# The carry between groups of sorted edges: added by DVE on the way out of PSUM instead of by PE

### Which function is being tuned?

```python
x = _layernorm(x + _L0_gnn_ref(x, edge_index, edge_attr_64, ...))   # not touched
x = _layernorm(x + _L1_gnn_ref(x, edge_index, L1_gnn_W))            # segment_sum over src, scaled by degree, @ W.T
x = _layernorm(x + _L2_gnn_ref(x, L2_gnn_W, L2_gnn_b, src, dst))    # segment_sum(x[src], dst) @ W.T + b
x = _layernorm(x + _L3_gnn_ref(x, edge_index, L3_gnn_W))            # softmax over edges of a node, weighted segment_sum
# dst is sorted and lies mostly at low nodes: dst = 100000 * uniform**2
```

### What was edited?

The carry row on PE and ACT goes. DVE compares the last key of the window before on all 128 partitions, and takes the transposed sums out of PSUM with one instruction that multiplies these matches by the last column of the sums before (a scalar for each partition) and adds the sums. DVE's comparison runs a window in front of that. In the second sum of convolutions the edge statistics run three windows in front instead of one.

```diff
...
     SPAN = CW * P
     BLOCK = [sum((4 - k) * P for k in range(n)) for n in range(5)]
     TRI = BLOCK[4]
-    ROOM = 2 * TRI + 7 * SPAN + 2 * D
+    ROOM = 2 * TRI + 7 * SPAN
 
     def __init__(self, nc, g, sc, tag, table, WT, side, rows, room, banks):
         self.nc, self.g, self.table, self.WT, self.side, self.rows = nc, g, table, WT, side, rows
...
         self.same = [room[:, s * TRI:(s + 1) * TRI] for s in two]
         self.key_row = [room[:, 2 * TRI + k * SPAN:2 * TRI + (k + 1) * SPAN] for k in range(3)]
         self.sumsT = [room[:, 2 * TRI + (3 + s) * SPAN:2 * TRI + (4 + s) * SPAN] for s in two]
-        self.carried = [room[0:1, 2 * TRI + (5 + s) * SPAN:2 * TRI + (6 + s) * SPAN] for s in two]
-        self.carry = [room[0:1, 2 * TRI + 7 * SPAN + s * D:2 * TRI + 7 * SPAN + (s + 1) * D] for s in two]
-        self.p_T, self.p_out, self.p_carry = banks[0:2], banks[2:4], banks[4:6]
+        self.carried = [room[:, 2 * TRI + (5 + s) * SPAN:2 * TRI + (6 + s) * SPAN] for s in two]
+        self.p_T, self.p_out = banks[0:2], banks[2:4]
         self.key_in = [sc.sem(f"{tag}_key_in{k}") for k in range(3)]
         self.added = [sc.sem(f"{tag}_added{c}") for c in range(WIN)]
-        (self.same_ready, self.summedT, self.sumsT_ready, self.carry_psum, self.carry_ready, self.summed,
-         self.sums_ready) = (
-            sc.sem(f"{tag}_{n}") for n in ("same_ready", "summedT", "sumsT_ready", "carry_psum", "carry_ready", "summed",
-                                           "sums_ready"))
+        self.same_ready, self.summedT, self.sumsT_ready, self.summed, self.sums_ready = (
+            sc.sem(f"{tag}_{n}") for n in ("same_ready", "summedT", "sumsT_ready", "summed", "sums_ready"))
 
     def load_keys(self, sp, w):
         wait(sp, self.same_ready, w - 1)
...
             for n in range(self.CW):
                 last = nc.tensor.matmul(self.p_T[s][:, n * P:self.SPAN], rows[:, w * self.CW + n, :],
                                         self.same[s][:, self.BLOCK[n]:self.BLOCK[n + 1]], start=(n == 0),
-                                        stop=(w == 0 and n == self.CW - 1), skip_group_check=True)
-            if w == 0:
-                last.then_inc(self.summedT, 1)
-
-        def add_carry(w):
-
-            s = w % 2
-            if w:
-                pe.wait_ge(self.carry_ready, w)
-                nc.tensor.matmul(self.p_T[s], self.carry[1 - s][:, :], self.carried[s][:, :], start=False, stop=True,
-                                 skip_group_check=True).then_inc(self.summedT, 1)
-
-        def take_carry(w):
-
+                                        stop=(n == self.CW - 1), skip_group_check=True)
+            last.then_inc(self.summedT, 1)
+
+        def project(w):
             s = w % 2
             pe.wait_ge(self.sumsT_ready, w + 1)
-            wait(pe, self.carry_ready, w - 1)
-            nc.tensor.matmul(self.p_carry[s][0:1, 0:D], self.sumsT[s][:, self.SPAN - 1:self.SPAN], self.g["ident"][:, :],
-                             start=True, stop=True).then_inc(self.carry_psum, 1)
-
-        def project(w):
-            s = w % 2
             wait(pe, self.sums_ready, w - 1)
             for c in range(self.CW):
                 last = nc.tensor.matmul(self.p_out[s][:, c * D:(c + 1) * D], self.sumsT[s][:, c * P:(c + 1) * P],
...
 
         window_sums(0)
         for w in range(self.windows):
-            add_carry(w)
             if w + 1 < self.windows:
                 window_sums(w + 1)
-            take_carry(w)
             project(w)
 
     def evacuate(self, act, w):
-        nc, s = self.nc, w % 2
-        act.wait_ge(self.summedT, w + 1)
-        wait(act, self.summed, w - 1)
-        nc.scalar.copy(self.sumsT[s], self.p_T[s]).then_inc(self.sumsT_ready, 1)
-        act.wait_ge(self.carry_psum, w + 1)
-        nc.scalar.copy(self.carry[s][:, :], self.p_carry[s][0:1, 0:D]).then_inc(self.carry_ready, 1)
         act.wait_ge(self.summed, w + 1)
-        nc.scalar.copy(flat(self.rows[:, w * self.CW:(w + 1) * self.CW, :]), self.p_out[s]).then_inc(self.sums_ready, 1)
+        self.nc.scalar.copy(flat(self.rows[:, w * self.CW:(w + 1) * self.CW, :]), self.p_out[w % 2]
+                            ).then_inc(self.sums_ready, 1)
 
     def compare(self, dve, w):
 
...
                                            self.key_row[w % 3][:, n * P:self.SPAN],
                                            self.g["sort_key"][:, self.side, e:e + 1], None, ALU.is_equal)
         if w:
-            last = nc.vector.tensor_scalar(self.carried[s][:, :], self.key_row[w % 3][0:1, :],
-                                           self.key_row[(w - 1) % 3][0:1, self.SPAN - 1:self.SPAN], None, ALU.is_equal)
+            wait(dve, self.sumsT_ready, w - 1)
+            last = nc.vector.tensor_scalar(self.carried[s], self.key_row[w % 3],
+                                           self.key_row[(w - 1) % 3][:, self.SPAN - 1:self.SPAN], None, ALU.is_equal)
         last.then_inc(self.same_ready, 1)
+
+    def take_in(self, dve, w):
+
+        nc, s = self.nc, w % 2
+        dve.wait_ge(self.summedT, w + 1)
+        wait(dve, self.summed, w - 1)
+        if w == 0:
+            nc.vector.tensor_copy(self.sumsT[s], self.p_T[s]).then_inc(self.sumsT_ready, 1)
+            return
+        dve.wait_ge(self.sumsT_ready, w)
+        nc.vector.scalar_tensor_tensor(out=self.sumsT[s], in0=self.carried[s],
+                                       scalar=self.sumsT[1 - s][:, self.SPAN - 1:self.SPAN], in1=self.p_T[s],
+                                       op0=ALU.mult, op1=ALU.add).then_inc(self.sumsT_ready, 1)
+
+    def compare_and_take_in(self, dve, w):
+        if w + 1 < self.windows:
+            self.compare(dve, w + 1)
+        self.take_in(dve, w)
 
 
 class ChunkNorm:
...
 
         @block.vector
         def _(dve):
-            for w in range(sums.windows):
+            def weigh(w):
                 at_w = rows[:, w * sums.CW:(w + 1) * sums.CW, :].rearrange("p e (h f) -> p (e h) f", h=HEADS)
                 by = weight[:, w * sums.CW:(w + 1) * sums.CW, :].rearrange("p e h -> p (e h)")
                 nc.vector.tensor_tensor(at_w, at_w, by.unsqueeze(2).to_broadcast([P, sums.CW * HEADS, HD]), ALU.mult)
-                sums.compare(dve, w)
+
+            weigh(0)
+            sums.compare(dve, 0)
+            for w in range(sums.windows):
+                if w + 1 < sums.windows:
+                    weigh(w + 1)
+                sums.compare_and_take_in(dve, w)
             norm.on_dve(dve)
 
 
...
     QUADS = EC // CW
     RING = 4
     TURNS = EC // WIN
+    AHEAD = 3
     SCALE = 1.0 / HD ** 0.5
     with Scope(nc, "conv") as sc:
         two = range(2)
-        room = sc.sb("room", [P, EdgeSums.ROOM])
+        room = sc.sb("room", [P, max(EdgeSums.ROOM, (RING + 4) * CW * D + EC * HEADS + 7 * 2 * LINES)])
         chunk_room = sc.sb("chunk_room", [P, ChunkNorm.ROOM])
         psum = sc.ps("psum", [P, 8, 512])
         banks = [psum[:, b, :] for b in range(8)]
...
         def _(pe):
             sums1.multiply(pe)
             pe.wait_ge(sums1.sums_ready, sums1.windows)
-            pe.wait_ge(sums1.carry_ready, sums1.windows)
             sums2.multiply(pe)
             pe.wait_ge(sums2.sums_ready, sums2.windows)
-            pe.wait_ge(sums2.carry_ready, sums2.windows)
 
             lines = ident[0:LINES, 0:LINES]
             pe.wait_ge(joined_ready, 1)
...
                 nc.scalar.activation(edge_std[:, at], edge_total[:, at], ACT.Sqrt, scale=1.0 / D
                                      ).then_inc(edge_std_ready, 1)
 
-            edge_square(0)
+            for w in range(AHEAD):
+                edge_square(w)
+                if w:
+                    edge_root(w - 1)
             for w in range(sums2.windows):
-                if w + 1 < sums2.windows:
-                    edge_square(w + 1)
-                edge_root(w)
+                if w + AHEAD < sums2.windows:
+                    edge_square(w + AHEAD)
+                if w + AHEAD <= sums2.windows:
+                    edge_root(w + AHEAD - 1)
                 if w:
                     sums2.evacuate(act, w - 1)
             sums2.evacuate(act, sums2.windows - 1)
...
         @block.vector
         def _(dve):
             ch = Chain(dve, dve_step)
+            sums1.compare(dve, 0)
             for w in range(sums1.windows):
-                sums1.compare(dve, w)
+                sums1.compare_and_take_in(dve, w)
             norm1.on_dve(dve)
 
             def edge_measure(w):
...
                 nc.vector.tensor_tensor(quad(w), quad(w), edge_rstd[:, at].unsqueeze(2).to_broadcast([P, CW, D]),
                                         ALU.mult)
 
-            dve.wait_ge(sums1.summedT, sums1.windows)
-            edge_measure(0)
+            dve.wait_ge(sums1.summed, sums1.windows)
+            for w in range(AHEAD):
+                edge_measure(w)
+                if w:
+                    edge_scale(w - 1)
+            sums2.compare(dve, 0)
```

(9 more changed lines are left out.)

### What does the profiler show before the change?

How to read it: one execution, slowest core, us unless ns; L and a number is a source line. 1 busy time by engine, 2 the same in 40 slices (tenths; PEclk the granted TensorE clock), 3 DMA queues, 4 the chain that set the end, 5 groups by cost and what they waited for, 6 DMA issues and landing times. The chain is left out here.

```text
span 4703.1 us, 52835 instructions
## 1 busy us (share of the span) xinstructions
PE 2950.8 (63%) x14046; PEld 2024.4 (43%) x14066; DVE 2832.2 (60%) x6185; ACT 2094.6 (45%) x4153; POOL 2981.2 (63%) x2477
## 2 busy tenths in 40 slices
PE   7885788899999944447989800466630065569400
PEld 4555788644444433337975400233320054435200
DVE  4559955433333378887863477533369985565567
ACT  4540000155555578993322466311146672212467
POOL 6726666455555567206758887778868847638860
PEclk9887889899999955558999955677765586679755
DMA  9993468633333378998975799544479921125899
GB/s 349 402 329 55 78 157 249 190 135 135 135 137 138 112 284 334 345 346 330 408 290 89 143 356 395 202 68 60 62 197 365 365 95 52 50 51 88 207 361 387
DMA packets 438327, 1003.08 MB, mean 213 GB/s; under 512 B 90012, under 2 KB 199126, under 8 KB 438058
## 3 DMA queue, kind: packets, MB, share of 16 engines
q1 hardware_dynamic: 233138, 779.50, 44.6%
q0 software_dynamic: 177184, 167.44, 18.8%
q10 hardware_dynamic: 27736, 53.12, 3.1%
HBM read 585.97 MB, written 413.82 MB: 213 GB/s over the span
## 5 line engine op out<-in xcount | busy, mean ns | idle before, releaser
L1673 POOL DMA_INDIRECT x<-l_rows,sort_own x392 | 627.5, 1601 | 210.7 <-issue 108.2
L1686 PE MATMUL conv_psum<-conv_room,l_rows 128*128 128x256 f32 (+3 forms) x784 | 328.0, 579 | 474.3 <-DVE conv_room L1741 310.0
L1686 PEld LDWEIGHTS conv_psum<-conv_room,l_rows 128*128 128x128 f32 x784 | 186.2, 249 | 671.9 <-issue 433.7
L768 POOL DMA_INDIRECT h<-l_rows,l_oi x196 | 345.7, 1764 | 181.1 <-DMA h<-l_rows,l_oi 75.6
L1580 POOL DMA_INDIRECT l_rows<-x1n,far_end x196 | 221.5, 1130 | 273.1 <-POOLq L263 213.7
L1232 ACT ACTIVATE mlp_act<-mlp_p_z,t,a 128x512 f32<-128x512 f32 x392 | 283.3, 773 | 232.0 <-PE mlp_p_z L1272 232.0
L1673 POOL DMA_INDIRECT u<-l_rows,sort_own x196 | 317.3, 1619 | 97.1 <-issue 57.6
L1272 PE MATMUL mlp_p_z<-mlp_hT,W1T 128*128 128x512 f32 x784 | 372.3, 597 | 1.6 <-DVE mlp_hT L1184 1.6
L1281 PE MATMUL mlp_p_z<-mlp_act,W2T 128*128 128x512 f32 x784 | 368.9, 593 | 0.0
L1511 PE MATMUL out_p_r<-ident,out_rb 128*128 128x128 f32 x784 | 193.0, 427 | 266.8 <-ACT out_rb L1490 266.8
L1197 DVE BATCH_NORM_STATS2 mlp_stats<-mlp_z 128x512 f32 (+1 forms) x196 | 135.7, 692 | 340.2 <-ACT mlp_z L1243 340.2
(11 more groups left out here) (350 smaller groups left out, 7948.8 us busy)
## 6 DMA issues: line engine op xcount, KB each, us to landing
x<-conv_chunk_room SPq DMA_DIRECT2D x196, 512.0 KB, 6.3
h<-prep_xb ACTq DMA_DIRECT2D x98, 512.0 KB, 7.3
l_arena<-h SPq DMA_DIRECT2D x98, 512.0 KB, 6.0
mlp_hb<-h SPq DMA_DIRECT2D x98, 512.0 KB, 3.6
z_t<-mlp_z POOLq DMA_DIRECT2D x98, 512.0 KB
out_zb<-z_t SPq DMA_DIRECT2D x98, 512.0 KB, 5.9
x1n<-out_y SPq DMA_DIRECT2D x98, 512.0 KB, 4.7
base_qb<-x1n SPq DMA_DIRECT2D x98, 512.0 KB, 6.9
```

The lines of the kernel that those rows point to most:

```text
L768: pool.indirect_dma_start(table, bass.IndirectOffsetOnAxis(ap=oi[:, e:e + 1], axis=0), rows[:, e, :], None, compute_op=ALU.add).then_inc(a ...
L1673: pool.indirect_dma_start(self.table, at, self.rows[:, e, :], None, compute_op=ALU.add).then_inc(self.added[c], 16)
L1686: last = nc.tensor.matmul(self.p_T[s][:, n * P:self.SPAN], rows[:, w * self.CW + n, :], self.same[s][:, self.BLOCK[n]:self.BLOCK[n + 1]], ...
```

### What were the times without the change?

| | |
|---|---|
| median of 3 runs | 4700.67 us (4694.65 to 4702.04) |
| the profiled execution | 4704.84 us, span 4703.1 us |
| PE busy | 2950.8 us (63%) |
| DVE busy | 2832.2 us (60%) |
| ACT busy | 2094.6 us (45%) |
| GpSimd (POOL) busy | 2981.2 us (63%) |
| mean granted TensorE clock | 0.772 |
| the three sums and what lies between | from about 2450 us of the span to its end |

### What did the forecast say?

The prediction took GpSimd's indirect DMAs to set the pace from first scatter to last gather, and DMA queues the last norm's end. 120 us in the second convolution plus 42 in the last layer: 4700 - 162, about 4538; predicted 4540, 4495 to 4600.

### What happened to the run time?

New time over old: 0.9655, so faster.

The changed kernel takes 4540.65 us (median of 4 runs, 4537.63 to 4543.3); the kernel before took 4701.35 us (median of 4) beside it. The ratio is 0.9655, with a 95% interval of 0.9642 to 0.9668: faster by about 161 us. The profiled execution has a span of 4540.4 us, 162.7 less than before.

A forecast was written before the change was run, and what follows sets the result against it.

The forecast's parts named there:

- the second convolution: Second convolution: scatter 20 us less, about 10 given back, source gather about 60 less, destination gather 50 less; 120 together.
- the last layer: Last layer: windows fall from 4.8 to 3.6 us, sums end 58 us earlier; about 42 us remain.
- the chain from the first scatter to the last gather: Where the change acts, GpSimd's indirect DMAs set the pace; PE's carry is only an indirect limit.
- The ring in the second sum: Second convolution's sum: windows fall from 10.5 us to an estimated 4.5 to 5.3 us.
- the carry's part in it: Second convolution's sum: the change takes both carry products and two ACT copies out of the ring; no separate size given.
- contention: Second scatter: 20 us less on GpSimd's chain, given back by about 10 us from contention with the norm.
- The gathers: Second convolution, GpSimd's chain: source gather about 60 us less, destination gather 50 us less; norm ends about 50 us into the former.
- The part of this that comes back through contention: Last layer: norm under the scatter at 341 GB/s all told against 385 alone; of 58 us about 42 remain.
- The rival way: Scatters meeting norm traffic take 2.5 us instead of 1.55, gathers gain nothing: 4715 us; chance of slower 0.02.

### Why was the prediction right, and which of its steps missed?

The prediction was 4540 us, in a range of 4495 to 4600; 4540.65 was measured. That the total is so close is luck: the second convolution gave 94 us where 120 were expected, and the last layer 69 us where 42 were.

**The main cause.** Two layer norms begin earlier, since the sums on which they wait are done earlier: a window of 512 edges takes 3.9 instead of some 10 us in the second convolution's sum, and 3.0 instead of 4.8 in the last layer's. In the second convolution the norm's first step moved from 3466 to 3142 us, while the scatter ran until 3495. Before, it ran beside the gather of the source rows until 3789 us, and only then, at 3805 us, did PE begin with these rows. With this norm alone held back until the scatter had landed, and all else as changed, the kernel took 4624.41 instead of 4540.65 us, 84 us of the 161; from the first scatter to the last sum it then took 1724 us, as long as before, where the changed kernel takes 1634. So the whole gain of the convolutions hangs on this norm's earlier start. Most of it does not need the whole of the overlap: with the edge statistics and the comparison in their old order, the norm began only 72 us before the source gather, but was over at 3714 us, before the destination gather began (3775 us), and the kernel took 4559.86 us, 19 us more than the changed one. With the last layer's sum alone put back to the old carry and order it took 4607.73 us: 67 us hang on the last norm, which then started 81 us later.

**What set the pace.** The prediction took GpSimd's indirect DMAs for the chain from the first scatter to the last gather, with PE's carry only behind it. That holds: the first sum was done 88 us earlier, and its scatter ended only 2 us earlier (its last started at 2827.2 us, before at 2829.2). A sum beside such a scatter pays only through what waits for its end.

**The ring in the second sum.** By the ring we mean the steps that each window goes through on PE, ACT and DVE before the next can start. The prediction expected 4.5 to 5.3 us a window instead of 10.5, and put both the carry's removal and the statistics' lead to this. It became 3.9 in the middle of the sum and 4.1 over all of it, limited at its end by the gather that feeds it. The step that missed is the carry's part in it. What opened the ring is the order: with the carry still on PE, and statistics and comparison further in front, the windows took 4.8 us, PE without a gap, and the kernel 4614.49 us, 92 us less than before, where the whole change to the convolutions, with the old last layer, brought 99; the intervals of the two overlap. With the carry on DVE and the old order they took 10.0 us, as before (9.9). Once the order is right, the carry's removal takes a window from 4.8 to 3.9 us.

But the kernel with the old order and the new carry too was fast, 4559.86 us: its second sum started 80 us earlier thanks to the shorter first sum, and its norm was over in time. Either half of the change alone brings most of the gain in the convolutions: of the 91 us from the first scatter to the last sum, the order alone 81, the carry alone 65.

**The step that was mis-sized down: contention.** The prediction gave the second scatter 20 us less waiting and 10 us more from the norm beside it. The waiting did fall by 21 us (20.9 before, none after), but from its first to the next stage's first instruction the scatter's stage went from 389 to 406 us (3493.7 - 3104.5, and 3502.8 - 3097.1), so that the contention was about 37 us. The prediction shows no row for its 10 us; the one norm beside which it had scatters in a row is the last, and the second norm is not like it: it also adds a bias on DVE. The scatters' own durations account for the 37 us. Of the 196 in the changed kernel, 83 began while DVE was in the norm's bias addition or in its multiplication by the norm's factor; they took 1.97 us on average, the others 1.56, and those 83 together took 35 us more than 83 at the 1.55 us that a scatter takes when nothing disturbs it. Beside the last norm, which has no bias addition, 25 of 118 began so, for 10.5 us. These are stretches of the changed kernel's second scatter beside the second norm (span; busy us of PE, PE's loads, DVE, ACT, GpSimd with counts; clock, DMA share, GB/s):

```profile
3300.00:3400.00 100.00, 0.00 (x0) 0.00 (x0) 85.16 (x105) 58.06 (x130) 85.37 (x49) 0.50 1.06 311
3400.00:3500.00 100.00, 0.00 (x0) 0.00 (x0) 98.94 (x125) 69.24 (x155) 82.82 (x45) 0.50 1.10 361
```

In the second, with DVE 99% busy and so at its limit, GpSimd puts out 45 scatters in 100 us, 2.2 us for each; beside the last norm, with DVE busy 152 of 226 us and a DMA share of 1.11, it is 117 in 226 us, 1.9 us for each.

**The gathers.** The source gather was to lose 60 us and lost 49 (313 to 264 us from its start to the next gather's); the destination gather 50, and lost 55. The 49 us are the same effect: before, 90 of the 196 source gathers began inside a bias addition of the norm, and after, 19 did; what all the 196 took beyond the 0.94 us of an undisturbed one fell from 69 to 20 us. The norm ended 64 us into this gather, where the prediction had about 50. Scatter and gathers together gave 87 us, and 94 with the 7 us by which the scatter began earlier; the prediction had 120.

**The step that was mis-sized the other way: the last layer.** The prediction let a window fall from 4.8 to 3.6 us, since it found DVE nearly as long as PE; it does not show DVE's terms. Measured are 3.0 us, with PE busy 145 of 146 us and DVE 141. The comparison of the carry was counted as new work for DVE, but it was there before, on one partition, and took about as long (486 ns for 1x512 before, 543 for 128x512 after); and records of neighbouring instructions of DVE overlap by 0.06 to 0.08 us each, so that their sum is more than the time they take. The sums ended 85 us earlier against their stage's start instead of 58, and the norm gave 69 us instead of 42. The part of this that comes back through contention was judged well: 16 us of the head start were lost, as forecast, beside a scatter at 354 GB/s in all against 377 without it.

**The rival way** was that scatters beside a norm would take 2.5 us each instead of 1.55 and the gathers gain nothing, for 4715 us; how that sum is made up is not shown, and 0.95 us on all 196 would be 186 us. In the stretches above they took 1.74 and 1.84 us each (2.0 and 2.2 with the gap to the next), and both gathers gained.

### What carries over to other kernels?

Ask of every stage that becomes shorter what waits for its end: the sum ahead of the first norm was done 88 us earlier and its own scatter ended only 2 us earlier, but it let the second sum start 80 us earlier, while two sums of the same code let a norm move under a scatter that was running anyway, for 161 us together. In a loop over windows, trace the ring through the programs' orders, not only through the data: a copy, a square and a comparison that stood one behind the other on ACT and DVE made windows of 10 us, although in one of them DVE had 3.1 us of work, ACT 1.8 and PE 6.4 at a mean granted clock of 0.74, and moving them one or two windows in front removed it without a change of the arithmetic: PE was then busy without a gap at a clock of 1.00, 4.8 us a window. When sizing contention, take the row from beside the very stage that will be the neighbour, and see in the timeline which of its instructions lengthen the ones beside them.

### What did the runs show of the hardware?

GpSimd's indirect DMAs took longer when they began inside a DVE tensor_tensor that reads two inputs from SBUF, and the DMA load beside them made no such difference. In the kernel before, a gather of the same size ran beside the first norm and another beside the second:

```profile
2840.00:2976.00 136.00, 0.00 (x0) 0.00 (x0) 108.49 (x189) 94.37 (x235) 106.44 (x98) 0.50 1.02 403
3493.00:3789.00 296.00, 0.00 (x0) 0.00 (x0) 292.83 (x368) 204.95 (x462) 239.67 (x183) 0.50 0.98 359
```

Beside the first, with 403 GB/s moving and DVE 80% busy, a gather took 136/98 = 1.39 us; beside the second, with 359 GB/s and DVE 99% busy, 296/183 = 1.62 us; with the norm over, in the changed kernel's destination gather, 243.8/195 = 1.25 us. The slower one has less traffic.

The timeline of the second shows where it is delayed (L1869 multiplies by the norm's factor, L1843 adds the bias, L1852 reduces):

```profile
3600.66 0.94 POOL L2065 DMA_INDIRECT l_rows<-x,far_end  x1 [0.31 <-issue]
3600.81 0.82 DVE L1869 TENSOR_TENSOR conv_chunk_room<-conv_chunk_room,conv_n_rstd 128x640 f32<-128x640 f32 x1
...
3601.55 1.22 DVE L1843 TENSOR_TENSOR conv_chunk_room<-conv_chunk_room,bL_all 128x1024 f32<-128x1024 f32 x1
3601.90 1.68 POOL L2065 DMA_INDIRECT l_rows<-x,far_end  x1 [0.30 <-issue]
...
3602.68 1.21 DVE L1852 TENSOR_REDUCE conv_n_total<-conv_chunk_room 128x8 f32<-128x1024 f32 x1
```

The gather at 3601.90 us began inside a bias addition that had 0.87 us to go, and took 0.74 us more than the one at 3600.66, which began before the multiplication did. In this stretch 90 gathers began inside a bias addition and took 1.68 us on average, and 90 began just ahead of a multiplication and took 0.94. In the changed kernel's second scatter each of the 83 scatters that began inside one of the norm's two tensor_tensor instructions took longer by what was left of the instruction less 0.13 us, to within 0.03 us. The 35 that began inside a reduction took 1.56 us, and the 26 of the last sum that began inside the addition from PSUM 1.58. Where none ran, a scatter took 1.55 us at 354 GB/s beside the last norm and 1.55 us at 36 GB/s with the second norm held back.

No run took DVE's instruction away with the traffic kept, so this rests on the times at which the instructions began. The Trainium skill, "GPSIMD Engine Reference", section "Key points", says that GpSimd shares its SBUF interfaces with VectorE and contends with DVE instructions that run in a two-port mode or read two inputs from SBUF; both of the norm's instructions are a tensor_tensor with two inputs in SBUF, and these rows agree.

A DVE comparison of one partition costs about as much as one of all 128: 498 ns for 1x512 in the convolutions before, 493 ns for 128x512 after, and 486 and 543 ns in the last layer. The one instruction that multiplies by a scalar for each partition and adds the sums from PSUM took 0.74 us for 128x512.
